# Router of a small metaformer: logits on two engines, two table loads and two squares moved, fillers and moving columns changed

**Profiler page.** One profiled execution on the slowest core, in us unless ns is written; L12 is line 12 of the kernel. 1 busy time (PEld: TensorE's weight loads), 2 busy tenths in 40 slices (PEclk: granted clock), 3 DMA queues, 4 the chain that ended last, 5 costly groups with the idle time before them and its releaser, 6 DMA issues.

```text
span 121.4 us, 2253 instructions
## 1 busy us (share of the span) xinstructions
PE 109.6 (90%) x819; PEld 74.7 (62%) x819; DVE 66.2 (55%) x151; ACT 43.5 (36%) x107; POOL 46.7 (38%) x37
## 2 busy tenths in 40 slices
PE   5889969968989999999999999899999999999850
PEld 4456649664524456557887867584896687644520
DVE  0154998645986791376640431692661185534880
ACT  2454260052000042286473007226215526452914
POOL 8799987000299689999700000000000000044000
PEclk9999999999999999999999999999999999999998
DMA  3997000000000000000000000000000000010005
GB/s 97 338 364 102 0 0 5 5 0 0 0 3 0 0 0 5 0 0 3 0 0 0 0 5 0 0 0 0 5 0 0 0 0 0 16 17 3 0 5 197
DMA packets 3683, 3.55 MB, mean 29 GB/s; under 512 B 2006, under 2 KB 3030, under 8 KB 3672
## 3 DMA queue, kind: packets, MB, share of 16 engines
q1 hardware_dynamic: 3240, 2.90, 8.3%
q10 hardware_dynamic: 432, 0.51, 1.5%
HBM read 2.81 MB, written 0.59 MB: 28 GB/s over the span
## 4 chain that ended last, share of the span: by engine, by line
PE 83%; ACT 6%; DVE 5%; issue 3%; ACTq 1%; DVEq 0%
PE PS L476 9%; PE PS L541 8%; PE PS L555 6%; PE PS L673 6%; PE PS L516 5%; PE PS L510 4%; PE PS L532 4%; PE PS L649 4%; PE PS L659 4%; PE PS L683 3%; PE PS L490 3%; PE PS L909 2%; PE PS L590 2%; PE PS L753 2%; PE PS L581 2%
## 5 line engine op out<-in xcount | busy, mean ns | idle before, releaser
L459 POOL TENSOR_TENSOR y<-h,x 128x576 f32<-128x576 f32 x2 | 2.8, 1400 | 49.2 <-DVE h L1160 49.2
L476 PE MATMUL PS<-spin 128*128 128x288 f32 x40 | 14.4, 476 | 1.3 <-DVE spin L1289 1.2
L1188 DVE TENSOR_TENSOR prods<-PS,vpad 128x432 f32<-128x432 f32 x24 | 13.1, 601 | 2.7 <-PE PS L555 2.3
L434 POOL TENSOR_TENSOR prods<-prods 128x576 f32<-128x576 f32 x6 | 8.4, 1406 | 13.3 <-DVE prods L1188 13.3
L961 ACT ACTIVATE sq<-PS 128x288 f32<-128x288 f32 x12 | 4.9, 412 | 23.0 <-PE PS L541 18.7
L541 PE MATMUL PS<-prods,cst 128*128 128x288 f32 x36 | 10.6, 426 | 0.0
L476 PEld LDWEIGHTS PS<-spin 128*128 128x128 f32 x40 | 7.5, 210 | 4.2 <-DVE spin L1289 1.2
L555 PE MATMUL PS<-attn,wpk 32*128 32x432 f32 x48 | 9.0, 572 | 0.9 <-DVE prods L1188 0.4
L541 PEld LDWEIGHTS PS<-prods,cst 128*128 128x128 f32 x36 | 6.3, 189 | 4.7 <-issue 3.4
L1177 DVE TENSOR_TENSOR prods<-PS,kpad 128x576 f32<-128x576 f32 x12 | 8.2, 750 | 0.6 <-ACT q_sb L1035 0.6
L1153 DVE COPY xc<-PS 128x288 f32<-128x288 f32 x10 | 4.5, 458 | 7.1 <-ACT sq L961 6.8
(11 more groups left out here) (136 smaller groups left out, 201.2 us busy)
## 6 DMA issues: line engine op xcount, KB each, us to landing
wpk<-in_pack SPq DMA_DIRECT2D x1, 849.0 KB, 6.1
ew<-in_experts SPq DMA_DIRECT2D x2, 256.0 KB, 7.0
U<-in_values SPq DMA_DIRECT2D x2, 162.5 KB
x_in<-in_x SPq DMA_DIRECT2D x2, 144.0 KB, 2.8
x_in<-in_x ACTq DMA_DIRECT2D x1, 288.0 KB, 4.8
result<-y SPq DMA_DIRECT2D x1, 288.0 KB, 2.1
qkv_bd<-in_qkv SPq DMA_DIRECT2D x1, 192.0 KB, 4.4
result<-y SPq DMA_DIRECT2D x1, 192.0 KB, 2.1
```

The source lines that it names most:

```text
L434: nc.gpsimd.tensor_tensor(total, a, prods[:, t, m * TRI + 1, :], ALU.add).then_inc(gsum_rdy[t], 1)
L476: nc.tensor.matmul(PS[:, bank, 0:HS], spin[:, 0:P], spin[:, :], start=True, stop=True)
L1188: nc.vector.tensor_tensor(prods[:, t, m * TRI:(m + 1) * TRI, q * QS:(q + 1) * QS].rearrange("p n (r c) -> p n r c", c=WW), PS[:, 4 + q, 0: ...
```

**Starting point.**

| what | value |
|---|---|
| median of 3 runs (lowest to highest) | 123.57 us (123.12 to 123.68) |
| the profiled execution's own time | 123.24 us |
| its span | 121.4 us |
| TensorE busy | 109.6 us (90% of the span) |
| TensorE's weight loads | 74.7 us (62%) |
| VectorE busy | 66.2 us (55%) |
| ScalarE busy | 43.5 us (36%) |
| GpSimd busy | 46.7 us (38%) |
| `keep_clock` (line 476) in all | 14.4 us |
| mean granted clock of TensorE | 0.997 of full |

**Computes.**

```python
logits = jnp.einsum('bsd,ed->bse', x, gate_w) + gate_b
probs = jax.nn.softmax(logits, axis=1)                 # over the tokens
vals, idx = jax.lax.top_k(probs.transpose(0, 2, 1), K) # 8 tokens for each expert
...
pooled = jnp.einsum('bked,bke->bed', gathered, topv)
h = jax.nn.gelu(jnp.einsum('ebd,edh->ebh', h, weight1), approximate=False)   # h: pooled and a one
out = jnp.einsum('ebh,eho->ebo', h, weight2)                                 # h: gelu and a one
weighted = jnp.einsum('beo,bke->bkeo', out, topv).reshape(Bn, K * E, O)
outputs = outputs.at[jnp.arange(Bn)[:, None], flat_idx].add(weighted)
```

**Change tried.** Of each tile's logits ScalarE adds the bias to the first half and VectorE to the second; `turn_y` waits for both ahead of its first transpose. For tile 1 the inverse of the exponentials' sum and the diagonal that carries it are made on VectorE instead of by logarithm, exponential and copy on ScalarE. The five fillers on either side of `hidden(0)` go, and one is placed on either side of `expert_out(0)`. In ScalarE's program the two squares of tile 0 stand ahead of `gelu(1)` and the table load behind it. The expert products move their 64 columns twice, the copy into columns that are not read.

```diff
-        OUT_AT, TURN_AT = 2 * ER, 4 * ER
+        OUT_AT, TURN_AT = 0, 4 * ER
...
-            return bass.AP(a.tensor, a.offset, [a.ap[0], (ER + EG * TB, NEG), (1, EG * TB)])
+            return bass.AP(a.tensor, a.offset, [a.ap[0], (2 * ER + EG * TB, NEG), (1, EG * TB)])
+
+        def twice(bank, k):
+
+            return PS[:, bank, 2 * k * ER:2 * (k + 1) * ER].rearrange("p (r e) -> p r e", r=2)
...
             def turn_y(t):
 
+                pe.wait_ge(logit_rdy[t], 2)
                 for c in range(NCH):
-                    if c in (0, 4):
-                        pe.wait_ge(logit_rdy[t], 1 + c // 4)
...
-                    last = nc.tensor.matmul(PS[:, CD[t][0], k * ER:(k + 1) * ER], ew1[:, k, :], pooled_e[:, t, :], start=False,
-                                            stop=True, skip_group_check=True)
+                    last = nc.tensor.matmul(twice(CD[t][0], k), ew1[:, k, :], pooled_e[:, t, :].unsqueeze(1).to_broadcast([P, 2, ER]),
+                                            start=False, stop=True, skip_group_check=True)
...
-                    last = nc.tensor.matmul(PS[:, CD[t][1], OUT_AT + k * ER:OUT_AT + (k + 1) * ER], ew2[:, k, :], hidT[:, t, :],
+                    last = nc.tensor.matmul(twice(CD[t][1], k), ew2[:, k, :], hidT[:, t, :].unsqueeze(1).to_broadcast([P, 2, ER]),
                                             start=False, stop=True, skip_group_check=True)
...
             replicate(0)
-            keep_clock(3, 7)
             pe.wait_ge(ew1_ld, 16)
             pe.wait_ge(ew2_ld, 16)
             hidden(0)
-            keep_clock(2, 7)
             turn_pick(1)
+            keep_clock(1, 7)
             expert_out(0)
+            keep_clock(1, 7)
             pooling(1)
...
             def logits(t):
-                if t == 0:
-                    act.wait_ge(pack_ld, 16)
-                for g in range(2):
-                    act.wait_ge(logit_done[t], g + 1)
-                    nc.scalar.activation(cut(logit, t)[:, g, :], PS[ER * g:ER * (g + 1), AB[t][g], 0:HS], ACT.Identity,
-                                         bias=con("gb", ER, ER * g)).then_inc(logit_rdy[t], 1)
+                act.wait_ge(logit_done[t], 1)
+                nc.scalar.activation(cut(logit, t)[:, 0, :], PS[0:ER, AB[t][0], 0:HS], ACT.Identity,
+                                     bias=con("gb", ER)).then_inc(logit_rdy[t], 1)
 
             def probabilities(t):
...
+                if t == 1:
+                    return
                 act.wait_ge(prob_rdy[t], 1)
...
             gelu(0)
             turned_y(1)
+            squares(2, 0, 0)
+            squares(2, 0, 1)
             gelu(1)
             nc.scalar.preload_act_table_set("natural_log_exp_and_others")
-            squares(2, 0, 0)
-            squares(2, 0, 1)
             inverse_std(2, 0)
...
+            def upper_logits(t):
+                dve.wait_ge(logit_done[t], 2)
+                nc.vector.tensor_scalar(cut(logit, t)[:, 1, :], PS[ER:2 * ER, AB[t][1], 0:HS], con("gb", ER, ER), None,
+                                        ALU.add).then_inc(logit_rdy[t], 1)
+
+            def inverse_sum(t):
+                dve.wait_ge(prob_rdy[t], 1)
+                nc.vector.reciprocal(prec[:, t:t + 1], psums[:, t:t + 1]).then_inc(prob_rdy[t], 2)
+
+            def weight_diagonal(t):
+                dve.wait_ge(prob_rdy[t], 3)
+                nc.vector.tensor_scalar(diag[:, t, :], idn[0:ER, 0:ER], prec[:, t:t + 1], None, ALU.mult).then_inc(prob_rdy[t], 1)
...
+            upper_logits(0)
             selection(0)
             scale(1, 1)
             turned_pick(0)
-            selection(1, lambda k: (pooled_images, pooled_experts)[k](0))
+            upper_logits(1)
+
+            def beside(k):
+
+                if k == 0:
+                    pooled_images(0)
+                else:
+                    inverse_sum(1)
+                    pooled_experts(0)
+                    weight_diagonal(1)
+
+            selection(1, beside)
```

**Outcome.** The edit saved 0.83% of the run time.

The changed kernel takes 122.53 us (122.23 to 122.75, six executions) where the kernel before took 123.63 us: 1.10 us less, ratio 0.9917 with a 95% interval of 0.9899 to 0.9935. The profiled execution took 122.46 us, its span is 120.7 us.

The account below looks back on a forecast made before the run. The prediction took TensorE to bound the kernel: -1.6 us (fillers), -0.15 (logits), +0.15 (wait before `hidden(0)`) and +0.1 (doubled columns) sum to -1.5 us, giving 122.0 us, range 121.4 to 123.0.

Parts of the forecast that it names:

- TensorE bounds the router, and fillers are its slack: From the gate matmul to the patches the waits are almost wholly TensorE; the filler cut takes 1.5 to 1.7 us off.
- What was hidden behind the fillers is ready: At `hidden(0)`, pooled sums are ready before the fillers began; the reciprocal now ahead on VectorE may show 0.1 to 0.2 us.
- the old load too late for an earlier `hidden(0)`: Gelu's table load, ending at 63.17 us, was too late for an earlier `hidden(0)`; expected now near 61.6 us.
- Logits on two engines give 0.15 us at the widening: ScalarE's second logit half (0.5 us) leaves the way to `rstd`, where TensorE waited only 0.17 us; 0.15 us gained.
- Doubled columns cost 0.1 us and do nothing else: In the expert products, moving the columns twice should cost next to nothing; 0.1 us allowed.
- a fall of the clock as the strongest way to lose: Fewer fillers halve the clock over 3 us of router matmuls; kernel ends near 125 us; chance of slower 0.08.
- Later stages pass the gain on: TensorE-bound stages after the router pass on the whole 1.5 us saved, giving 122.0 us.

**Why the prediction was right, and where a step missed.**

The forecast was 122.0 us (121.4 to 123.0), 1.5 us less; 122.53 us were measured, 1.10 less. Direction and range held. The main cause of the measured outcome is the filler schedule: from the gate products to the first scatter the chain fell from 19.38 to 17.74 us, and with the filler schedule as the only change it fell to 17.84. That this gain shows in the kernel's time is owed to the doubled moving columns: without them TensorE's clock falls in most executions and the kernel takes about 128 us; fillers and doubled columns alone took 122.61. In part the forecast came true by luck, as the part that holds the clock stood in its sum as a cost only.

- **TensorE bounds the router, and fillers are its slack.** Right: the chain of waits in the router stays almost wholly on TensorE. Net, 1.65 us of fillers left the chain: three and two fillers (1.65 and 1.17 us) went, and two single ones came (0.68 and 0.49 us, 1.17 together). With the old fillers put back into the changed kernel it took 123.93 us, ratio 1.0044 to the kernel before (1.0009 to 1.0080).
- **What was hidden behind the fillers is ready.** Right. The first expert products, `hidden(0)`, start 0.13 us behind the copies of the pooled sums (0.15 forecast); the gelu table load ends at 61.43 us (about 61.6 forecast). The forecast called the old load too late for an earlier `hidden(0)`, and that was wrong: with only fillers and columns changed the load ended at 63.40 us and delayed nothing in the chain, `expert_out(0)` followed its filler at 64.94 us without a wait, and the kernel took 122.61 us.
- **Logits on two engines give 0.15 us at the widening.** Right in size: from the gate to the widening (the products behind the layer norm's `rstd`) 2.56 us became 53.52 - 51.11 = 2.41. With only fillers and columns changed it stayed 2.56.
- **Doubled columns cost 0.1 us and do nothing else.** The cost was right: added to the new fillers they make the way from the gate to the first scatter 17.90 us instead of 17.84, and from there to the convolution products it is 9.28 us with them, 9.23 before the change, 0.11 us in all. But that they are what makes the filler cut possible was missed. With the changed kernel's columns moved once, three of four executions took 127.7 to 128.4 us at a mean granted clock of 0.94, as most with the filler schedule alone did (128.2 us): in the traces TensorE's clock falls to half from about 73 to 87 us, and the first convolution products take 4.09 us instead of 2.14. The forecast named a fall of the clock as the strongest way to lose, put it at 3 us of work where the trace shows 14 us at half, and did not see that the change pays against it. Why the doubled columns hold the clock up is open.
- **Later stages pass the gain on.** This step failed. At the convolution products the gain was 1.58 us. In the last layer of the profiled execution the clock was at 0.50 between 113.5 and 116.5 us (1.00 before the change), its second products took 3.84 us instead of 2.16, and 0.81 us were given back by the end of the last addition; in a second traced execution of the same kernel it was 0.56. One execution at a mean clock of 1.000 took 122.0 us, the forecast's figure.

That the fall in the last layer comes and goes is shown: both traced executions of the changed kernel have it (mean clocks 0.984 and 0.986), and five of its eleven executions under 123 us, at 0.990 to 1.000, cannot have one as long. Why it comes was not settled. With three fillers added behind the router, so that the last layer came at about its old time, the one traced execution had a full clock there (second products 2.12 us), and so had the one traced with a filler in the last layer's wait for its token. With the three fillers the kernel took 124.14 us, with the one in the wait 122.30, against 122.53: no clear gain. Part of the scatter in these times comes from elsewhere: by the kernel's first products alone, which no edit touches, all traced executions but one reach the gate between 51.11 and 52.12 us.

In the windows read from these traces the granted clock is 1.00 or 0.50, with mixed values only where a window spans a change. The Trainium skill, "TensorE: Matmul & The Clock Gate", Part 1 (The HAM clock gate), names the same two levels, 2.4 and 1.2 GHz, and this case's trace agrees (1.00 and 0.50). That section of the Trainium skill also says that the window of the monitor behind the gate runs freely and doesn't begin anew with a kernel. The changed kernel, which had the fall in two traced executions and not in one at a mean clock of 1.000, agrees with that, though no run here tests it.

**What to carry to other kernels.**

A second copy of real work can do what fillers were there for: if products of 64 columns take nearly as long as those of 128 (0.84 and 0.89 us for the four of `expert_out(0)` under the new fillers), moving the columns twice costs about 0.1 us over four stages and lets a net 1.65 us of fillers go. Try a cut of fillers with the granted clock of every execution in hand, not with one profile, and follow it to the end of the kernel: in the profiled execution the saving was whole at 78 us and half of it was gone at the last addition. A mean clock alone doesn't say where it was low: 0.988 and 0.990 came, in two traces, only from the end of the span, with TensorE's work done. When a change has a part that seems to do nothing, take it out alone before calling it idle.

**What the runs showed of the hardware that was not expected.**

The clock fell while TensorE was hardly idle. In the 14 us from 60 to 74 us TensorE was busy for 13.87 us with the new fillers alone, whose clock falls at the end of this stretch. With the doubled columns added, and nothing else, it was 13.87 us too, and in the changed kernel 13.81; in both the clock doesn't fall there. The profile's busy time does not tell them apart. The windows (us, busy us, clock, DMA share, GB/s), first of the new fillers alone, then of the changed kernel:

```profile
60.00:74.00 14.00, 13.87 (x93) 0.99 0.01 1
74.00:87.00 13.00, 12.55 (x58) 0.50 0.00 0
```

```profile
60.00:74.00 14.00, 13.81 (x90) 1.00 0.01 1
74.00:87.00 13.00, 12.40 (x91) 1.00 0.01 1
```

Once down, it stayed at half for 14 us (73 to 87 us) although TensorE was busy for 12.55 of 13 us of it, and the kernel lost about 5.6 us by it (128.2 us, against 122.6 with the doubled columns added).
